# A Mamba-2 block's chunk loop: the old state's products move into the diagonal products' bank

## The chip, the cores and the metric

The kernel runs on one core of a Trainium2 chip, as one program. The metric is device time in microseconds (us), the median of three runs. The core's engines are TensorE (PE in the profile, PEld its weight loads), VectorE (DVE), ScalarE (ACT), GpSimd (POOL) and SyncE (SP), which issues copies.

## The reference

A normalisation, a Mamba-2 mixer, a normalisation with the residual, and then a gated feed-forward block, on 1024 rows of 512. Only the mixer's scan is touched by the change. Cut to that:

```python
Y_diag = jnp.einsum('bclsh,bcshp->bclhp', M, X)            # M = (C.B) * exp(segsum(A_dt))
decay_states = jnp.exp(A_cs[..., -1:] - A_cs)
states = jnp.einsum('bclhn,bclhp->bchpn', B_decay, X)
...
prev_states = new_states[:, :-1]
sdo = jnp.exp(A_cs).transpose(0, 2, 3, 1)
Y_off = jnp.einsum('bclhn,bchpn->bclhp', Cc, prev_states) * sdo[..., None]
y = (Y_diag + Y_off).reshape(b, L, H, P) + D_res
```

There are 128 heads of 64 channels, a state of 128, and 8 chunks of 128 rows. The output of a chunk is the sum of the products inside the chunk (Y_diag) and of the product of C with the state that the earlier chunks left (Y_off), scaled by exp of the running sum of A.

## The kernel before

A prologue normalises the input, projects B, C and dt, and writes tables to HBM: for each chunk and head group the rows of B, C and the masked products C.B (`bcg_scratch`), and three bf16 parts of the running sums. Then come eight head groups (J = 0 to 7), each of two units (q = 0, 1), and after the two units an output projection for the group. A feed-forward stage ends the kernel. All matmuls of projections split their fp32 operands into a high and a low part and take three products for one.

A unit covers 16 heads as four tiles of 128 channels (two heads in each). It projects four tiles, convolves and transposes them, and projects the gate in eight halves of 12 matmuls each: halves 0 to 2 before the chunk loop, halves 3 to 7 (the late ones) inside it. Then the chunk loop runs over c = 0 to 7. Nothing reorders the work: every engine runs the order written in its block, and semaphores tie the engines together.

In a chunk TensorE does, in this order (function `unit` under `block.tensor`):
- the old state's products, state by C, into the bank `YO` (L1448, c > 0);
- the new state's products, B by xdec, into `ST` (L1456, c < 7);
- the sums for chunk c+1 into `D` (L1387), and the sum for exp(A) into `EB` (L1394);
- the diagonal products into `YD` (L1469): eight matmuls with 64 columns, for the two heads of each tile;
- perhaps a late gate half (`FOLLOW`: after chunks 0, 1, 3, 5 and 6).

ScalarE takes the absolute value of the sums in PSUM (L1058), writes their exp to `m_t` in SBUF (L1063) and exp(A) to `edec` (L1068), and empties gate halves (L1080). VectorE does, per chunk: y_off = YO times edec (L1241); state = carried + ST (L1246); hsc += YD (L1251), which frees the bank YD; m_t times the masked products for chunk c+1 (L1194); hsc += y_off (L1258); and at chunks 0, 4 and 7 the low part of a weight tile (L1035, L1039). POOL scales xdec (L1325) and the carried state (L1351).

SP's queue holds the copies in one order. `load_bcg` (L969) fills one of two buffers `bcg[c % 2]`, 768 KB, for chunk c once the diagonal products of chunk c-2 are done (`s_yd`), and w_raw (L964) is loaded ahead of the weight splits. In the prologue `group(g, ...)` issues the loads and stores of group g, and the three stores of `lnd_scratch` (L422) stand between groups 5 and 6.

Of the kernel before, what the change touches and what calls it, by code (L numbers as in the profile page):

```python
# [72 lines left out]
def build(nc, x, w_bcdt, w_main, w_ffn, w_down, bc_par, conv_par, norm_w, dt_bias, a_log,  # L73
          ident_c, tri_c, after_c, ones_c, rows_c, out):
    ctx = ExitStack()
    with ctx:
# [37 lines left out]
        half_st = sb("half_st", [KS, P], BF16)  # L114
        rows_f = sb("rows_f", [KS, 8], F32)
# [175 lines left out]
def prologue(nc, a):  # L291
# [3 lines left out]
    dts_dram, lnd_dram, w_main = a["dts_dram"], a["lnd_dram"], a["w_main"]  # L295
    w_hi, w_lo, w_raw, hb, mv, rstd, eps_t, x_sb, stats = (
        a[n] for n in ("w_hi", "w_lo", "w_raw", "hb", "mv", "rstd", "eps_t", "rows_sb", "stats"))
    sums_mv, sums_st, half_st, rows_f = (a[n] for n in ("sums_mv", "sums_st", "half_st", "rows_f"))
    ctx = ExitStack()
    with ctx:  # L300
# [23 lines left out]
        rest = sb("prest", [HEADS, L], F32)  # L324
        most = sb("pmost", [HEADS, 1], F32)
# [22 lines left out]
        s_scaled, s_lnd, s_lrest, s_lst = sem("scaled"), sem("lnd"), sem("lrest"), sem("lst")  # L348
        s_part, s_parta, s_keep = sem("part"), sem("parta"), sem("keep")
# [7 lines left out]
        with nc.Block() as block:  # L357
            @block.sync
            def _(sp):
# [71 lines left out]
                sp.wait_ge(s_lst, 16 * 3)  # L431
                sp.wait_ge(s_lnb, 1)
# [3 lines left out]
            def _(pool):  # L436
# [7 lines left out]
                pool.tensor_copy(half_st[:, :].rearrange("k (r d) -> k r d", r=2),  # L444
                                 rows_f[:, 6:8].unsqueeze(2).to_broadcast([KS, 2, HD])).then_inc(s_pat, 1)
# [50 lines left out]
            def _(act):  # L496
# [35 lines left out]
                def decays():  # L532
# [12 lines left out]
                    act.wait_ge(s_cum, 3)  # L545
                    act.activation(part[0][:, :], banks(2, 2), ACT.Copy).then_inc(s_parta, 1)
# [54 lines left out]
            def _(dve):  # L601
# [264 lines left out]
def heads(nc, a):  # L866
    w_main, banks = a["w_main"], a["banks"]
    bcg_dram, acs_dram, lnd_dram, dts_dram = a["bcg_dram"], a["acs_dram"], a["lnd_dram"], a["dts_dram"]
    sums_mv, sums_st, half_st, cpar = (a[n] for n in ("sums_mv", "sums_st", "half_st", "cpar"))
# [4 lines left out]
    with ctx:  # L874
# [12 lines left out]
        edec = [sb(f"edec{s}", [P, UC], F32) for s in range(2)]  # L887
# [3 lines left out]
        y_off = sb("y_off", [P, UC], F32)  # L891
# [13 lines left out]
        s_d, s_dabs, s_dexp, s_e, s_eexp, s_m = (sem(n) for n in ("d", "dabs", "dexp", "e", "eexp", "m"))  # L905
# [51 lines left out]
        with nc.Block() as block:  # L957
            @block.sync
            def _(sp):
# [12 lines left out]
                def unit(J, q):  # L972
# [17 lines left out]
                    for n in range(first + UP, first + UT + 3):  # L990
                        load_w(J, n)
# [765 lines left out]
```

## Time and profile before

| | us |
|---|---|
| median of 3 runs | 1994.24 (1993.87 to 1995.03) |
| the profiled execution | 1994.17 |
| its span, first to last instruction | 1992.3 |

| engine | busy us | share of the span |
|---|---|---|
| TensorE | 1908.6 | 96% |
| TensorE weight loads | 1539.9 | 77% |
| VectorE | 1394.7 | 70% |
| ScalarE | 1144.0 | 57% |
| POOL | 513.9 | 26% |

The mean granted clock is 0.993 of full speed. TensorE's busy time is modelled and its matmuls overlap, so the share alone doesn't say how near it is to its peak; what is read instead is the start of one instruction after another, and what an engine waited for. Times below are counted from the first instruction of the span.

### The profile page before, as it was taken

What the parts mean: (1) busy time and instruction counts of PE and PEld (TensorE: products, weight loads), DVE (VectorE), ACT (ScalarE), POOL (GpSimd) and SP (SyncE); (2) the same over time, 40 slices, a digit from 0 to 9 for tenths busy, and PEclk for the clock granted to TensorE, in tenths of its full rate; (3) what the DMA queues carried; (4) which work ended last, traced back from release to release, by engine and by line L of the source; (5) the groups of instructions that cost most, each with busy time, mean ns of one, the idle gap of its engine ahead of it and who ended that gap; (6) DMA issues with size and microseconds to landing.
All of it is one profiled execution on the core that took longest, in us unless ns stands there. A gap on an engine that the chain in (4) does not pass through costs nothing. (4 is left out here: it accounts for less than half of the span.)

```text
span 1992.3 us, 30528 instructions
## 1 busy us (share of the span) xinstructions
PE 1908.6 (96%) x10946; PEld 1539.9 (77%) x10946; DVE 1394.7 (70%) x1646; ACT 1144.0 (57%) x1461; POOL 513.9 (26%) x374
## 2 busy tenths in 40 slices
PE   6899999999999999999999999999999999968997
PEld 5687877887788778877887788778877887757886
DVE  7766687668866786778677867785778577873236
ACT  4544586457645764576467646764676467632233
POOL 1341350135013511351135113511351035200001
PEclk9999999999999999999999999999999999989999
DMA  2364333333333333333333333333333333411122
GB/s 92 101 187 152 114 123 100 98 113 121 99 102 112 114 106 102 112 111 109 101 112 109 112 102 112 109 111 102 112 109 106 102 116 107 151 53 37 48 69 90
DMA packets 102698, 210.90 MB, mean 106 GB/s; under 512 B 14848, under 2 KB 41088, under 8 KB 102592
## 3 DMA queue, kind: packets, MB, share of 16 engines
q1 hardware_dynamic: 100208, 205.37, 32.0%
q0 software_dynamic: 2384, 3.94, 0.6%
q8 instruction: 88, 1.44, 0.3%
q14 instruction: 18, 0.15, 0.0%
HBM read 191.97 MB, written 17.30 MB: 105 GB/s over the span
## 5 line engine op out<-in xcount | busy, mean ns | idle before, releaser
L60 PE MATMUL psum<-xT_hi,w_hi 128*128 128x512 f32 x1336 | 542.7, 406 | 20.2 <-DVE w_lo L1035 10.6
L62 PE MATMUL psum<-xT_hi,w_lo 128*128 128x512 f32 x1336 | 523.4, 392 | 0.0
L61 PE MATMUL psum<-xT_lo,w_hi 128*128 128x512 f32 x1336 | 522.6, 391 | 0.0
L1340 POOL TENSOR_TENSOR hsc<-hb,cpar 128x1024 f32<-128x1024 f32 x64 | 137.3, 2145 | 889.0 <-ACT hb L1128 889.0
L1223 DVE SCALAR_TENSOR_TENSOR hb<-psum,cpar,hb 128x1023 f32<-128x1023 f32 x189 | 242.3, 1282 | 130.7 <-ACT hb L1109 126.2
L60 PEld LDWEIGHTS psum<-xT_hi,w_hi 128*128 128x128 f32 x1336 | 251.7, 188 | 93.6 <-issue 22.9
L62 PEld LDWEIGHTS psum<-xT_hi,w_lo 128*128 128x128 f32 x1336 | 251.6, 188 | 55.0
L61 PEld LDWEIGHTS psum<-xT_lo,w_hi 128*128 128x128 f32 x1336 | 252.1, 189 | 47.6
L1194 DVE TENSOR_TENSOR m_t<-m_t,bcg 128x1024 f32<-128x1024 f32 x128 | 184.1, 1438 | 85.0 <-ACT m_t L1063 84.8
L68 PE MATMUL psum<-w_hi,g_hi 128*128 128x512 f32 x512 | 206.1, 403 | 3.0 <-DVE g_lo L1275 2.6
L70 PE MATMUL psum<-w_hi,g_lo 128*128 128x512 f32 x512 | 202.9, 396 | 0.0
L69 PE MATMUL psum<-w_lo,g_hi 128*128 128x512 f32 x512 | 202.9, 396 | 0.0
L1058 ACT ACTIVATE psum<-psum 128x1024 f32<-128x1024 f32 x128 | 129.5, 1012 | 116.6 <-PE psum L1387 116.6
L1325 POOL TENSOR_TENSOR xdec<-rows_sb,dts 128x512 f32<-128x512 f32 x112 | 140.2, 1260 | 137.8 <-PE psum L1456 132.3
L1028 ACT ACTIVATE w_hi<-w_raw,nwt 128x512 fp32r<-128x512 f32 x128 | 92.3, 721 | 127.3 <-PE psum L70 126.8
L1039 DVE SCALAR_TENSOR_TENSOR w_lo<-w_raw,nwt,w_hi 128x512 fp32r<-128x512 f32 x128 | 96.0, 750 | 95.9 <-ACT w_hi L1028 95.9
L1063 ACT ACTIVATE m_t<-psum,ln_bound 128x1024 f32<-128x1024 f32 x128 | 142.8, 1116 | 10.3
L1469 PEld LDWEIGHTS psum<-m_t,rows_sb 128*64 128x64 f32 x2048 | 109.2, 136 | 49.4 <-issue 33.9
L1035 DVE TENSOR_TENSOR w_lo<-w_raw,w_hi 128x512 fp32r<-128x512 f32 x126 | 122.7, 974 | 35.1 <-ACT w_hi L1025 35.1
L1469 PE MATMUL psum<-m_t,rows_sb 128*64 128x128 f32 x2048 | 140.1, 279 | 0.0
L1080 ACT ACTIVATE gate<-psum 128x512 f32<-128x512 f32 x128 | 76.6, 598 | 110.5 <-PE psum L62 110.5
L1109 ACT ACTIVATE hb<-psum,cpar 128x1024 f32<-128x1024 f32 x63 | 75.9, 1204 | 99.7 <-PE psum L62 86.1
(154 smaller groups left out, 3060.9 us busy)
## 6 DMA issues: line engine op xcount, KB each, us to landing
bcg<-bcg_scratch SPq DMA_DIRECT2D x128, 768.0 KB, 4.3
w_raw<-w_main SPq DMA_DIRECT2D x256, 256.0 KB, 2.6
w_raw<-w_ffn SPq DMA_DIRECT2D x22, 256.0 KB, 2.6
w_raw<-w_down SPq DMA_DIRECT2D x22, 256.0 KB, 2.5
w_raw<-w_bcdt SPq DMA_DIRECT2D x17, 256.0 KB, 3.1
bcg_scratch<-hb SPq DMA_DIRECT2D x8, 512.0 KB, 3.5
bcg_scratch<-pb_st SPq DMA_DIRECT2D x8, 512.0 KB, 3.4
bcg_scratch<-pg_st SPq DMA_DIRECT2D x8, 512.0 KB, 4.6
```

The costliest lines, as they stand in the source:

```text
L60: pe.matmul(out, w_hi[:, w], x_hi[:, kc, cols], start=(kc == 0), stop=False)
L61: pe.matmul(out, w_hi[:, w], x_lo[:, kc, cols], start=False, stop=False)
L62: last = pe.matmul(out, w_lo[:, w], x_hi[:, kc, cols], start=False, stop=(kc == KC - 1))
L68: pe.matmul(out, x_hi[:, rows], w_hi[:, :], start=first, stop=False)
L69: pe.matmul(out, x_hi[:, rows], w_lo[:, :], start=False, stop=False)
L70: return pe.matmul(out, x_lo[:, rows], w_hi[:, :], start=False, stop=final)
L1063: act.activation(m_t[c % 2][:, :, :], D.rearrange("p (r n) -> p r n", r=2), ACT.Exp, bias=a["ln_bound"][:, :], scale=-1.0).then_inc(s_dexp, 1)
L1194: dve.tensor_tensor(v, v, bcg[c % 2][:, :, 2, :].unsqueeze(1).to_broadcast([P, 2, UP, P]), ALU.mult).then_inc(s_m, 1)
L1223: dve.scalar_tensor_tensor(hb[i % 2][:, s:], U[i % 2][:, :L - s], cpar[:, 4 * q + i, TAPS - 1 - s:TAPS - s], hb[i % 2][:, s:], ALU.mult, A ...
L1325: pool.tensor_tensor(pairs(xdec[c % 2][:, :]), pairs(hst[:, c, :]), by_head(0, c, q), ALU.mult).then_inc(s_xdec, 1)
L1340: pool.tensor_tensor(hsc[:, 4 * q + i, :], hb[i % 2][:, :], cpar[:, 4 * q + i, TAPS + 1:TAPS + 2].to_broadcast([P, L]), ALU.mult).then_inc ...
L1469: last = pe.matmul(YD[r * HD:(r + 1) * HD, tok(i)], hst[:, c, x0:x0 + HD], m_t[s][:, r, tok(i)], start=True, stop=True)
```

## The change

- exp(A) is computed once in the prologue for all heads and chunks, and stored to HBM (`ecs_scratch`) by 32 small copies. In the loop `load_ecs` reads a row of 4 KB for chunk c (two heads by four tiles by 128 rows) into all 128 partitions of `cdec[c % 2]`, 512 KB, right behind `load_bcg` on SP's queue, when the products of chunk c-2 are done. VectorE multiplies it in place by C (`decayed_c`).
- The old state's products are then state by cdec, with 64 columns, and add into the diagonal products' bank YD. YO, EB, edec, y_off and their instructions on TensorE, ScalarE and VectorE are gone.
- The banks that are free become a second pair for the sums. `sum_decays` runs two chunks ahead instead of one; ScalarE writes the exp back to PSUM in place, and the decay product reads it there and writes m_t.
- VectorE's order in a chunk becomes: multiply cdec for c+1, state, decay product for c+1, hsc += YD.
- The five late gate halves, 20 steps of three matmuls, are dealt out over the chunks as `STEPS` says.

```diff
+                act.activation(ecs[:, :, :], banks(2, 2).rearrange("p (c t) -> p c t", c=NC), ACT.Exp)\
+                   .then_inc(s_ecs, 1)
                 act.activation(part[0][:, :], banks(2, 2), ACT.Copy).then_inc(s_parta, 1)
...
+                sp.wait_ge(s_ecs, 1)
+                for J in range(G):
+                    for r in range(2):
+                        for q in range(2):
+                            h = 16 * J + 8 * r + 4 * q
+                            sp.dma_start(ecs_dram[J, q, :, r, :, :].rearrange("c i t -> i c t"), ecs[h:h + UP, :, :])\
+                              .then_inc(s_ecst, 16)
                 group(G - 2, 1, True)
...
-        D, EB, YD, YO, ST = banks(2, 2), banks(6), banks(7), banks(0), banks(1)
+        D, ST, YD = [banks(2, 2), banks(0, 2)], banks(6), banks(7)
-        FOLLOW = {0: 3, 1: 4, 3: 5, 5: 6, 6: 7}
+        STEPS = (4, 3, 3, 3, 2, 3, 2, 0)
+        DONE = {0: 3, 2: 4, 3: 5, 5: 6, 6: 7}
...
+                def load_ecs(J, q, c):
+                    wait(sp, s_yd, done8(J, q, c - 1))
+                    sp.dma_start(cdec[c % 2][:, :, :].rearrange("p r n -> p (r n)"),
+                                 ecs_dram[J, q, c].partition_broadcast(P)).then_inc(s_ecs[c % 2], 16)
...
                     for c in range(NC - 2):
                         load_bcg(J, q, c + 2)
+                        load_ecs(J, q, c + 2)
...
+                def decayed_c(J, q, c):
+                    loads = 4 * (2 * J + q) + c // 2 + 1 if c % 2 else 3 * (2 * J + q) + c // 2
+                    dve.wait_ge(s_ecs[c % 2], 16 * loads)
+                    dve.wait_ge(s_bcg[c % 2], 16 * (8 * J + 4 * q + c // 2 + 1))
+                    v = cdec[c % 2][:, :, :].rearrange("p r (i l) -> p r i l", i=UP)
+                    dve.tensor_tensor(v, v, bcg[c % 2][:, :, 1, :].unsqueeze(1).to_broadcast([P, 2, UP, P]),
+                                      ALU.mult).then_inc(s_cd, 1)
...
                         pe.wait_ge(s_m, done8(J, q, c) + 1)
                         if c:
                             pe.wait_ge(s_y1, done8(J, q, c))
+                            pe.wait_ge(s_cd, done7(J, q, c))
                         for i in range(UP):
                             for r in range(2):
                                 x0 = i * P + r * HD
                                 last = pe.matmul(YD[r * HD:(r + 1) * HD, tok(i)], hst[:, c, x0:x0 + HD],
-                                                 m_t[s][:, r, tok(i)], start=True, stop=True)
+                                                 m_t[s][:, r, tok(i)], start=True, stop=(c == 0))
+                            if c:
+                                for r in range(2):
+                                    x0 = i * P + r * HD
+                                    last = pe.matmul(YD[r * HD:(r + 1) * HD, tok(i)], state[s][:, x0:x0 + HD],
+                                                     cdec[s][:, r, tok(i)], start=False, stop=True)
                         last.then_inc(s_yd, 1)
-                        if c in FOLLOW:
-                            gate_half(J, q, FOLLOW[c])
+                        if c + 2 < NC:
+                            sum_decays(J, q, c + 2)
+                        gate_steps(J, q, sum(STEPS[:c]), sum(STEPS[:c + 1]))
```

VectorE, a chunk in the middle of a loop, before. h_yo, h_eexp, h_s, h_carry, h_yd, h_bcg and h_dexp are the semaphores of the old state's products, exp(A), the new state's products, the carried state, the diagonal products, the bcg copies and the exp; lines are those of the kernel before.

```order
L1241 TENSOR_TENSOR y_off<-psum,edec 128x512 [waits h_y2,h_eexp,h_yo]
L1246 TENSOR_TENSOR state<-carried,psum 128x512 [waits h_carry,h_s]
L1251 TENSOR_TENSOR hsc<-hsc,psum 128x4x128 [waits h_yd]
L1194 TENSOR_TENSOR m_t<-m_t,bcg 128x1024 [waits h_bcg1,h_dexp]
L1258 TENSOR_TENSOR hsc<-hsc,y_off 128x4x128 [waits h_t1,h_y1]
```

The same place in the changed kernel, with its own line numbers: L1223 is the multiply of cdec by C (h_ecs is the copy into cdec), L1271 the state, L1212 the decay product, L1278 the sum into hsc.

```order
L1223 TENSOR_TENSOR cdec<-cdec,bcg 128x1024 [waits h_bcg0,h_ecs0]
L1271 TENSOR_TENSOR state<-carried,psum 128x512 [waits h_carry,h_s]
L1212 TENSOR_TENSOR m_t<-psum,bcg 128x1024 [waits h_yd,h_bcg0,h_dexp]
L1278 TENSOR_TENSOR hsc<-hsc,psum 128x4x128 [waits h_yd]
L1223 TENSOR_TENSOR cdec<-cdec,bcg 128x1024 [waits h_bcg1,h_ecs1]
```

The instruction that waits for copies stood fourth and now stands first, so the state, the decay product and the sum into hsc come behind it.

SP's queue in one chunk loop, before: the last copies of a unit, in the order of issue.

```order
L969 DMA bcg<-bcg_scratch 128x1536 x2
L964 DMA w_raw<-w_main 128x512 [waits h_lo] x7
L969 DMA bcg<-bcg_scratch 128x1536 [waits h_yd] x2
L964 DMA w_raw<-w_main 128x512 [waits h_lo]
L969 DMA bcg<-bcg_scratch 128x1536 [waits h_yd] x4
```

And now, for the same stretch (L982 is the bcg copy, L988 the copy into cdec, L977 the weights):

```order
L982 DMA bcg<-bcg_scratch 128x1536 x2
L988 DMA cdec<-ecs_scratch 128x1024
L977 DMA w_raw<-w_main 128x512 [waits h_lo] x7
L982 DMA bcg<-bcg_scratch 128x1536 [waits h_yd]
L988 DMA cdec<-ecs_scratch 128x1024 [waits h_yd]
L982 DMA bcg<-bcg_scratch 128x1536 [waits h_yd]
L988 DMA cdec<-ecs_scratch 128x1024 [waits h_yd]
L977 DMA w_raw<-w_main 128x512 [waits h_lo]
L982 DMA bcg<-bcg_scratch 128x1536 [waits h_yd]
L988 DMA cdec<-ecs_scratch 128x1024 [waits h_yd]
```

Behind every bcg copy for a chunk from 1 on there is now a copy into cdec that waits for the same products.

TensorE, one chunk in the changed kernel (L1482 the new state's products, L1492 the diagonal ones, L1497 the old state's, L1406 the sums):

```order
L1482 MATMUL psum<-xdec,bcg 128x128 [waits h_xdec,h_state,h_bcg1]
L1482 MATMUL psum<-xdec,bcg 128x128 x3
L1492 MATMUL psum<-m_t,rows_sb 64x128 [waits h_cd,h_y1,h_m]
L1492 MATMUL psum<-m_t,rows_sb 64x128
L1497 MATMUL psum<-cdec,state 64x128 x2
L1492 MATMUL psum<-m_t,rows_sb 64x128 x2
L1497 MATMUL psum<-cdec,state 64x128 x2
L1492 MATMUL psum<-m_t,rows_sb 64x128 x2
L1497 MATMUL psum<-cdec,state 64x128 x2
L1492 MATMUL psum<-m_t,rows_sb 64x128 x2
L1497 MATMUL psum<-cdec,state 64x128 x2
L1406 MATMUL psum<-sums_mv,sums_st 128x512 x2
```

The old state's products stood at a chunk's head and waited for the state alone; they now stand two by two between the diagonal products, whose group waits for the multiply (h_cd), the decay product (h_m) and the sum into hsc (h_y1). The sums stand behind the group, not ahead of it.

## Rows read from the trace of the kernel before

**Rows 1.** The page, engines' busy time; then TensorE's longest wait inside the groups (--waits).

```profile
PE 1908.6 (96%) x10946; PEld 1539.9 (77%) x10946; DVE 1394.7 (70%) x1646; ACT 1144.0 (57%) x1461; POOL 513.9 (26%) x374
...
PE psum L60 <- DVE w_lo L1035: 10.6, 16, 2.0
```

**Rows 2.** Timeline, TensorE, one chunk loop: start us, us, engine, line, operation, xcount.

```profile
679.45 1.13 PE L1456 MATMUL psum<-xdec,bcg 128*128 128x128 f32 x8
...
687.60 1.09 PE L1469 MATMUL psum<-m_t,rows_sb 128*64 128x128 f32 x16
688.62 0.50 PE L60 MATMUL psum<-xT_hi,w_hi 128*128 128x512 f32 x1
...
691.48 1.05 PE L1448 MATMUL psum<-bcg,state 128*128 128x128 f32 x8
692.37 1.06 PE L1456 MATMUL psum<-xdec,bcg 128*128 128x128 f32 x8
...
703.44 0.59 PE L1387 MATMUL psum<-sums_mv,sums_st 128*128 128x512 bf16 x2
703.87 0.38 PE L1394 MATMUL psum<-sums_mv,half_st 128*128 128x512 bf16 x1
704.18 1.09 PE L1469 MATMUL psum<-m_t,rows_sb 128*64 128x128 f32 x16
...
718.13 1.05 PE L1448 MATMUL psum<-bcg,state 128*128 128x128 f32 x8
719.11 1.09 PE L1469 MATMUL psum<-m_t,rows_sb 128*64 128x128 f32 x16
```

**Rows 3.** Timeline, VectorE, the same loop; last, a group by line (--lines).

```profile
684.52 1.69 DVE L1194 TENSOR_TENSOR m_t<-m_t,bcg 128x1024 f32<-128x1024 f32 x1 [1.48 <-ACT m_t L1063]
...
691.13 1.89 DVE L1194 TENSOR_TENSOR m_t<-m_t,bcg 128x1024 f32<-128x1024 f32 x1
...
696.14 1.23 DVE L1194 TENSOR_TENSOR m_t<-m_t,bcg 128x1024 f32<-128x1024 f32 x1 [0.31 <-ACT m_t L1063]
697.28 1.56 DVE L1258 TENSOR_TENSOR hsc<-hsc,y_off 128x512 f32<-128x512 f32 x1
...
699.59 0.68 DVE L1246 TENSOR_TENSOR state<-carried,psum 128x512 f32<-128x512 f32 x1
...
705.32 0.69 DVE L1251 TENSOR_TENSOR hsc<-hsc,psum 128x512 f32<-128x512 f32 x1 [0.82 <-PE psum L1469]
...
L724 DVE TENSOR_TENSOR pg_st<-psum,tri 128x1024 f32<-128x1024 f32 x8 | 9.7, 1217 | 2.7 <-PE psum L828 2.7
```

**Rows 4.** Timeline, POOL, the same loop.

```profile
690.88 1.05 POOL L1351 TENSOR_TENSOR carried<-state,dts 128x512 f32<-128x512 f32 x1
```

**Rows 5.** Copies: line L969, a timeline row, issues with KB and us to landing.

```profile
DMA to landing us min/median/max: 4.1/4.3/6.1
...
688.73 0.34 SPq L969 DMA_DIRECT2D bcg<-bcg_scratch  x1
...
bcg<-bcg_scratch SPq DMA_DIRECT2D x2, 768.0 KB, 5.2
...
ones<-ones_c SPq DMA_DIRECT2D x1, 64.0 KB, 4.6
palog<-a_log SPq DMA_DIRECT2D x1, 64.0 KB, 5.1
```

**Rows 6.** Timelines of the prologue and the loop's first copies; last, a wait of TensorE.

```profile
141.70 0.46 SPq L394 DMA_DIRECT2D w_raw<-w_bcdt  x1
...
181.04 0.98 SPq L986 DMA_DIRECT2D sums_st<-lnd_scratch  x3
...
153.47 0.69 DVE L492 TENSOR_TENSOR w_lo<-w_raw,w_hi 128x512 fp32r<-128x512 f32 x1 [1.64 <-ACT w_hi L477]
...
154.78 0.48 PE L60 MATMUL psum<-xT_hi,w_hi 128*128 128x512 f32 x1
...
PE psum L828 <- DVE prest L680: 1.6, 1, 1.6
```

More of the change, by code:

```diff
@@ L677, in cumulate @@
                 def cumulate():
+                    dve.wait_ge(s_ecs, 1)
                     dve.wait_ge(s_parta, 1)
@@ L886, in heads @@
         m_t = [sb(f"m_t{s}", [P, 2, UC], F32) for s in range(2)]
-        edec = [sb(f"edec{s}", [P, UC], F32) for s in range(2)]
+        cdec = [sb(f"cdec{s}", [P, 2, UC], F32) for s in range(2)]
         xdec = [sb(f"xdec{s}", [P, UC], F32) for s in range(2)]
@@ L1386, in sum_decays @@
                     for r in range(2):
-                        last = pe.matmul(banks(2 + r), sums_st[:, r, tok(c)], sums_mv[:, :, tok(c)],
-                                         start=True, stop=True)
+                        last = pe.matmul(D[c % 2][:, r * BANK:(r + 1) * BANK], sums_st[:, r, tok(c)],
+                                         sums_mv[:, :, tok(c)], start=True, stop=True)
                     last.then_inc(s_d, 1)
-                def sum_starts(J, q, c):
-                    wait(pe, s_eexp, done7(J, q, c - 1))
-                    pe.matmul(EB, half_st[:, :], sums_mv[:, :, tok(c)], start=True, stop=True).then_inc(s_e, 1)
                 def hs_tile(J, q, i):
@@ L1421, in gate_half, with gate_steps @@
                     last.then_inc(s_mm if s else s_g, 1)
+                def gate_steps(J, q, low, high):
+                    for step in range(low, high):
+                        j, kc = 3 + step // KC, step % KC
+                        n, s = UT * q + UP + j // 2, j % 2
+                        cols = slice(s * BANK, (s + 1) * BANK)
+                        w = slice(kc * P, (kc + 1) * P)
+                        if kc == 0:
+                            pe.wait_ge(s_gev, done8(J, q, j) - 1)
+                            pe.wait_ge(s_lo, JW * J + n + 1)
+                        pe.matmul(GATE[s], w_hi[n % 2][:, w], xT_hi[:, kc, cols], start=(kc == 0), stop=False)
+                        pe.matmul(GATE[s], w_hi[n % 2][:, w], xT_lo[:, kc, cols], start=False, stop=False)
+                        last = pe.matmul(GATE[s], w_lo[n % 2][:, w], xT_hi[:, kc, cols], start=False,
+                                         stop=(kc == KC - 1))
+                        if kc == KC - 1:
+                            last.then_inc(s_mm if s else s_g, 1)
                 def unit(J, q, started):
@@ L1430, in unit @@
                             pe.wait_ge(s_sums, 16 * 10 * (2 * J + q + 1))
-                            wait(pe, s_dexp, done8(J, q, 0))
+                            wait(pe, s_m, done8(J, q, 0))
                             if q == 0:
@@ L1445, in unit @@
                             pe.wait_ge(s_state, done7(J, q, c))
-                            wait(pe, s_t1, done7(J, q, c - 1))
-                            for i in range(UP):
-                                last = pe.matmul(YO[:, tok(i)], state[s][:, tok(i)], b[:, i, 1, :],
-                                                 start=True, stop=True)
-                            last.then_inc(s_yo, 1)
-                        else:
-                            pe.wait_ge(s_tev, tile4(J, q, UP))
                         if c < NC - 1:
@@ L1728 @@
     k = np.arange(P)
-    rows = np.zeros((KS, 8), np.float32)
+    rows = np.zeros((KS, 6), np.float32)
     for part in range(3):
@@ L1736 @@
                 rows[row, 4 + r] = 1.0
-                rows[row, 6 + r] = 1.0
     arrays = {
```

89 lines of the change are left out of this document (39 added, 50 removed).

## The prediction

> **What bounds the kernel now.** I read the engines' shares first: TensorE is busy in 96% of the span, and its longest wait in the head groups is 10.6 us over sixteen places [rows 1]. So in the chunk loops TensorE sets the time, and the other engines only have to stay ahead of it. Then I read TensorE's rows of one chunk loop (the third group, second unit). It runs from 679.45 to the end of chunk 7's diagonal products, 719.11 + 1.09 = 720.20: 40.75 us with nothing idle in between [rows 2]. There are sixteen such loops (8 groups x 2 units), and I take them as alike. One piece after another: chunk 2 starts with the old state's products at 691.48 and the new state's at 692.37, so 0.89 each; the two sums take 0.43 (703.44 to 703.87), exp(A)'s own sum 0.31 (to 704.18), the diagonal products 1.02 until the next instruction (687.60 to 688.62) and 1.09 until their last end; a late gate half of 12 matmuls takes 2.86 (688.62 to 691.48); a product group before a diagonal group takes 0.98 (718.13 to 719.11) [rows 2]. Next come VectorE's rows of the same loop [rows 3] and the copies [rows 5]: they are hidden now, and the question is whether they stay so.
>
> **What TensorE saves.** Per chunk 1 to 7 the 0.89 of old-state products go, and eight 64-column products join the diagonal group. No row shows a group of sixteen, so it is bounded: nothing extra if all ran beside the first eight, 2 x 0.89 = 1.78 if none paired. The eight diagonal products, half as wide, take 1.02 where four full ones take 0.89, so they do run in pairs; I take 0.89, and the group becomes 1.91, or 1.98 to its last end. What is really saved is exp(A)'s sum, 0.31, per chunk. Dealing the halves out costs nothing by the same matmul price (nine take 2.15, six 1.43). Added up without any wait, from the end of chunk 1's products to the end of chunk 7's: chunk 1 leaves sums and nine steps, 2.58; chunks 2, 3 and 5 take 0.98 + 1.91 + 2.58 = 5.47 each; chunk 4, with six steps, 4.75; chunk 6, with six and no sums, 4.32; chunk 7 1.98: 30.1, where before it was 720.20 - 688.69 = 31.5.
>
> **What stands before chunk 2.** Before: 688.69 - 679.45 = 9.24. After: sums for chunk 1 0.43, state 0.98, diagonal 1.02, sums 0.43, gate half 2.86, state 0.98, products 1.98: 8.68, a gain of 0.56 in first units. In second units ScalarE has squares ahead of chunk 1's exp, and VectorE's product stands at 684.52 after a wait for it [rows 3]; it ends then 1.2 later, and the sum into hsc and the products follow: 0.3 gain.
>
> **The new chain.** The copy that fills cdec for chunk c+2 may only start when chunk c's products are done, since they read the same buffer; bcg's copy, waiting for the same, stands ahead of it on SP's queue. On VectorE the new multiply (cdec by C) is the first instruction of a chunk and waits for both copies; behind it stand, in order, the state, the decay product and the sum into hsc. The sum into hsc empties the bank that the next products need. So from the end of chunk c's products to the end of chunk c+2's there is one chain:
> - SP issues: products end at 688.69, copy at 688.73, 0.04 [rows 2, 5].
> - bcg lands: 4.3 after its issue [rows 5]. The second copy: a pair of bcg copies issued together has median 5.2, so its second one takes about 6.0, issued 0.4 later, and lands 2.0 after the first for 768 KB; for cdec's 512 KB two thirds of that, 1.3. Together 5.6. Bounds: 4.3 (it lands with the first) and 6.3 (as dear as 768 KB). I take 5.6, nearest to the pair.
> - VectorE starts, 0.05 (products end 688.69 on TensorE; such a start is seen at 705.32, behind 704.18 + 1.09 [rows 2, 3]). Multiply: as the old decay product, 1.23 alone, 1.14 until the next one starts [rows 3]. State 0.68, less the same overlap, 0.59. Decay product, now reading PSUM: 1.22 by the PSUM row of that shape, so 1.14. Sum into hsc 0.69. Together 3.56.
> - TensorE starts, 0.05, and runs the products, 1.98.
> Sum: 0.04 + 5.6 + 0.05 + 3.56 + 0.05 + 1.98 = 11.28. Three such steps lead from chunk 1 to chunk 7: 33.8, against 30.1 of work and 31.5 before. So TensorE will wait in the loop: in each odd chunk some, most before chunk 7, where there is the least of its own work to cover the chain (chunk 5 to 7: 0.43 + 2.15 + 0.98 + 1.91 + 1.43 + 1.98 = 8.9 of 11.3, 2.4 of wait). Per unit: +2.3 - 0.56 = +1.74 in first units, +2.3 - 0.3 = +2.0 in second ones; 8 x 3.74 = +29.9.
>
> On VectorE the swap is even: the old state's multiply and sum of 512 columns each go, a 1024-column multiply comes; before, it had the same amount to do, but none of it waited for a copy younger than a chunk. ScalarE loses the 512-column exp; it isn't late in either kernel. The decay product shows 1.23 with POOL still and 1.89 with POOL's carried running at 690.88 beside it [rows 3, 4]. In the chain the new multiply starts about 5.7 after the products' end, when POOL's xdec is long done, so I take 1.23; if the two met, each step would be 0.66 longer, 3 x 16 x 0.66 = 32. The Trainium skill (SBUF — State Buffer, Who interferes with whom) has a VectorE instruction with two SBUF inputs and a GpSimd one that reads SBUF exclude each other for the whole instruction. By that rule the decay product, whose input moves to PSUM, gets out of POOL's way, and the new multiply gets into it; the sum would be 2027 if they miss each other and 2059 if they meet.
>
> **The prologue.** 32 small copies of the new table stand in SP's queue ahead of the last projection weights, whose copy left at 141.70. Three such small ones took 0.98 [rows 6], so 32 take 10.5, and the weights leave at 152. They land 2.6 later and need a split: before, the split's low half ran at 153.47 and TensorE began with it at 154.78 [rows 6]. So TensorE waits about 2. One more exp of 1024 columns on ScalarE lengthens a wait that is already there (1.6, [rows 6]). I take 3; none at all and 5 are the bounds.
>
> Sum: the profiled execution took 1994.17, its span is 1992.3, and the runs' median 1994.24, so no correction. 1994.2 + 29.9 + 3 = **2027**.
>
> **Rivals.**
> 1. The second copy rides in the first one's gaps and lands by 4.4. A step is then 10.1, below TensorE's own work except in the last: 30.1 - 8.9 + 10.1 = 31.3, so -0.2 - 0.43 per unit, 16 times, +3: **1987**. With no wait at all it would be 16 x (-1.4 - 0.43) + 3: 1968. For it: the 1.3 rests on one kind of row, the pair's. Against it: that pair's second copy does land later [rows 5]. Chance 0.17.
> 2. The two balance: the copy lands at about 4.9, a step is 10.6, the loop is as long as before within 0.2 us, 1990 to 1998. Chance 0.07.
> 3. Slower still, by one mechanism: all 128 rows of the copy read the same 4 KB of HBM and come at half speed, 1.3 more per step, 48 steps: **2089**. Against it: the only broadcast copy, palog, landed in 5.1, beside 4.6 for an ordinary one of its size issued just before [rows 5]. The Trainium skill (DMA: Bandwidth & Descriptors, Latency and other measured facts) has copies with an aliased row pitch fall to 103 GB/s, which for 512 KB would be 5.1 instead of 1.3, and by that rule the time would be about 2210, an estimate from the page's figure; no row here shows it. Chance 0.07 for this rival, and 0.05 that POOL is met throughout (2059) or that the products don't pair (+0.89 per step, 2070).
> 4. The forecast, 2008 to 2056 with landings of 5.2 to 6.2 after bcg's issue: 0.64.
>
> **How the numbers follow.** A run of this kernel can tell some 0.2%, 4 us, from no change. Faster 0.17, same 0.07, slower 0.64 + 0.12 = 0.76. The range reaches down to rival 1 and up past the meeting with POOL: 1984 to 2062, leaving the no-wait case and the slow copies outside.
>
> **What would show it.** In the changed profile: TensorE waits at the diagonal products' line, released by VectorE's sum into hsc, longest before chunk 7; VectorE idle ahead of the cdec multiply, released by the DMA into cdec, nearly once a chunk; that copy landing about 5.2 after its own issue (0.4 after bcg's); the product group 1.9 long; the loop about 42.5 long. It would be wrong if cdec lands by 4.9 after bcg's issue, if TensorE's waits sit at the state's products instead, or if the loop is under 40.75.

## The result and the profile after

The changed kernel takes 2045.52 us (median, 2044.19 to 2048.69), against 1994.09 before: a ratio of 1.0259, interval 1.0246 to 1.0271. It is slower, as forecast, but by 51 us instead of 33. The profiled execution took 2044.19 with a span of 2042.4, 50.1 more than before.

First the page after: the engines' busy line and the two copies of the loop (KB each, median us to landing). The busy line answers to the one of [rows 1].

```profile
PE 1888.1 (92%) x11730; PEld 1537.7 (75%) x11730; DVE 1327.3 (65%) x1534; ACT 1080.8 (53%) x1350; POOL 499.6 (24%) x373
...
bcg<-bcg_scratch SPq DMA_DIRECT2D x128, 768.0 KB, 4.4
...
cdec<-ecs_scratch SPq DMA_DIRECT2D x112, 512.0 KB, 5.2
```

TensorE is busy for 20 us less than before and idle for 70 us more. Next the waits of TensorE, then those of VectorE (us in total, times, longest):

```profile
PE psum L1492 <- issue: 34.9, 69, 0.6
PE psum L1492 <- DVE hsc L1278: 26.9, 16, 2.7
...
DVE cdec L1223 <- DMA cdec<-ecs_scratch: 151.3, 90, 3.7
```

Line 1492 is the diagonal products. Sixteen of their waits, the one before chunk 7 in each loop, are put down to VectorE's sum into hsc; TensorE starts 0.26 us after that sum ends. The other 69 are called "issue", which means that the profile names no releaser; in each of them TensorE starts 0.10 us after the same sum, as in the two timelines below. By chunk, 47 of the 85 waits stand before chunks 2, 4 and 6 (26.6 us), 16 before chunk 7 (26.9), 13 before chunk 5 (4.9), 8 before chunk 1 of second units (3.0) and one before chunk 3.

The loops measured from the first matmul of chunk 0's new state to the end of chunk 7's products, mean of eight each in the profiled run, with what else makes up the span:

| us | before | after | |
|---|---|---|---|
| start of the first loop | 202.72 | 211.06 | +8.3 |
| loop, first units | 40.60 | 42.43 | 8 x 1.83 |
| loop, second units | 40.73 | 43.51 | 8 x 2.78 |
| from a first unit's loop to the second's | 35.83 | 36.12 | 8 x 0.29 |
| from a group's last loop to the next group | 82.99 | 83.33 | 7 x 0.34 |
| after the last loop | 271.4 | 271.6 | +0.3 |

The two rows between loops hold the sums for chunk 1, 0.45, which now stand ahead of the loop. Together +50.2: the loops with these sums are 42 us of it (0.45 for the first loop among them), the rest of the prologue 7.9.

**One link of the chain.** Timeline rows of the loop that [rows 2, 3] show of before, which now starts at 699.76; from chunk 3's last product to chunk 5's, in order of time: TensorE, SP twice, VectorE four times, TensorE twice.

```profile
719.67 0.39 PE L1497 MATMUL psum<-cdec,state 128*64 128x128 f32 x4
...
720.10 0.34 SPq L982 DMA_DIRECT2D bcg<-bcg_scratch  x1
720.63 0.60 SPq L988 DMA_DIRECT2D cdec<-ecs_scratch  x1
...
725.61 1.23 DVE L1223 TENSOR_TENSOR cdec<-cdec,bcg 128x1024 f32<-128x1024 f32 x1 [1.50 <-DMA cdec<-ecs_scratch]
726.75 0.68 DVE L1271 TENSOR_TENSOR state<-carried,psum 128x512 f32<-128x512 f32 x1
727.35 1.22 DVE L1212 TENSOR_TENSOR m_t<-psum,bcg 128x1024 f32<-128x1024 f32 x1
728.48 0.68 DVE L1278 TENSOR_TENSOR hsc<-hsc,psum 128x512 f32<-128x512 f32 x1
...
729.26 0.44 PE L1492 MATMUL psum<-m_t,rows_sb 128*64 128x128 f32 x4 [0.28 <-issue]
...
730.81 0.42 PE L1497 MATMUL psum<-cdec,state 128*64 128x128 f32 x4
```

The products end at 720.06. The copies leave at 720.10 and 720.63, the second has landed when VectorE starts at 725.61, the sum into hsc ends at 729.16, TensorE starts 0.10 later, and the products end at 731.23: 11.17 us, where the prediction has 11.28. Ahead of chunk 7, where the prediction has the longest wait, TensorE's row in the same loop is this:

```profile
741.85 0.44 PE L1492 MATMUL psum<-m_t,rows_sb 128*64 128x128 f32 x4 [2.54 <-DVE hsc L1278]
```

In this loop the copy for chunk 7 came late (the last section has it); the sixteen waits there are 1.7 us on average, where the prediction has 2.4.

**The link that was left out.** The prediction begins its chain at chunk 1. The same buffers link chunk 0 to chunk 2. Same loop, TensorE's products of chunk 0, SP, POOL, VectorE, and chunk 2's products:

```profile
700.74 1.10 PE L1492 MATMUL psum<-m_t,rows_sb 128*64 128x128 f32 x16
...
701.16 0.33 SPq L977 DMA_DIRECT2D w_raw<-w_main  x1
701.88 0.34 SPq L982 DMA_DIRECT2D bcg<-bcg_scratch  x1
702.40 0.33 SPq L988 DMA_DIRECT2D cdec<-ecs_scratch  x1
...
707.69 1.51 POOL L1371 TENSOR_TENSOR carried<-state,dts 128x512 f32<-128x512 f32 x1
709.17 2.04 POOL L1345 TENSOR_TENSOR xdec<-rows_sb,dts 128x512 f32<-128x512 f32 x1
...
707.53 0.76 DVE L1056 TENSOR_TENSOR w_lo<-w_raw,w_hi 128x512 fp32r<-128x512 f32 x1 [1.25 <-ACT w_hi L1046]
708.21 2.08 DVE L1223 TENSOR_TENSOR cdec<-cdec,bcg 128x1024 f32<-128x1024 f32 x1
...
712.71 0.44 PE L1492 MATMUL psum<-m_t,rows_sb 128*64 128x128 f32 x4 [0.60 <-issue]
```

From 701.84 to 714.68: 12.84. In first units the late copy sets this link: with a weight copy 0.7 us ahead of the pair, cdec lands 6.1 us after its issue in the median, where it is 5.0 in the links behind (that the weight copy is the reason was not tested). In second units the multiply also stands behind a weight split and meets POOL: 2.08 instead of 1.23 here, and 1.4 to 2.1 in the eight. The delay is chunk 3's too, since its products come behind chunk 2's on TensorE. The Trainium skill (SBUF — State Buffer, Who interferes with whom) has a VectorE instruction with two SBUF inputs and a GpSimd one that reads SBUF exclude each other. The trace agrees: carried ends at 709.20, 1.09 before the multiply does, and xdec, begun at 709.17, takes 2.04 and ends 0.92 after it. But they meet in this link of second units, not in every link.

Links of the trace in us, mean of eight units each (first units, second units):

| products of chunk | 0 to 2 | 1 to 3 | 3 to 5 | 5 to 7 | 1 to 7 |
|---|---|---|---|---|---|
| prediction | left out | 11.28 | 11.28 | 11.28 | 33.8 |
| after | 12.34, 12.94 | 11.73, 11.84 | 11.23, 11.20 | 11.34, 11.88 | 34.3, 34.9 |

**The prologue.** SP's rows, then TensorE's, then a table by stage (us of the stage, busy time and instructions of each engine, granted clock, DMA share, GB/s):

```profile
143.62 12.69 SPq L431 DMA_DIRECT2D ecs_scratch<-pecs  x32
156.35 0.38 SPq L396 DMA_DIRECT2D w_raw<-w_bcdt  x1
...
160.50 0.80 PE L60 MATMUL psum<-xT_hi,w_hi 128*128 128x512 f32 x1 [3.56 <-DVE w_lo L500]
...
157.00:160.50 3.50, 0.00 (x1) 0.00 (x1) 0.69 (x1) 1.41 (x2) 0.00 (x0) 0.88 0.79 232
160.50:164.00 3.50, 3.50 (x8) 2.81 (x9) 3.08 (x3) 1.34 (x2) 0.00 (x0) 0.50 1.00 279
164.00:166.00 2.00, 2.00 (x6) 1.53 (x5) 1.89 (x2) 1.06 (x1) 0.00 (x0) 0.50 0.92 276
166.00:168.00 2.00, 2.00 (x9) 1.62 (x9) 0.00 (x0) 0.00 (x0) 0.00 (x0) 0.87 1.10 334
```

The 32 stores take 12.69 instead of 10.5, the weights' copy leaves at 156.35, TensorE waits 3.56, and then the granted clock is 0.50, its lower level of 1.2 GHz, for 5.5 us: (5.5 x 0.50) + (2 x 0.13) = 3.0 us of work lost beside the wait. Before, the same matmuls ran at 1.00.

### The profile page after: what moved, and what is told of

It is laid out like the page before. It is cut to its first block and busy times, and to the rows that moved or that the text cites. A ratio compares the mean times of both kernels' runs of the same rounds, so it can differ in the third digit from the quotient of the medians.

```text
span 2042.4 us, 31983 instructions
## 1 busy us (share of the span) xinstructions
PE 1888.1 (92%) x11730; PEld 1537.7 (75%) x11730; DVE 1327.3 (65%) x1534; ACT 1080.8 (53%) x1350; POOL 499.6 (24%) x373
## 3 DMA queue, kind: packets, MB, share of 16 engines
q1 hardware_dynamic: 117488, 264.63, 39.2%
## 5 line engine op out<-in xcount | busy, mean ns | idle before, releaser
L60 PE MATMUL psum<-xT_hi,w_hi 128*128 128x512 f32 x1016 | 411.0, 405 | 24.1 <-DVE w_lo L1056 10.5
L62 PE MATMUL psum<-xT_hi,w_lo 128*128 128x512 f32 x1016 | 399.2, 393 | 0.0
L61 PE MATMUL psum<-xT_lo,w_hi 128*128 128x512 f32 x1016 | 399.0, 393 | 0.0
L1492 PE MATMUL psum<-m_t,rows_sb 128*64 128x128 f32 x2048 | 205.6, 278 | 61.9 <-issue 34.9
L60 PEld LDWEIGHTS psum<-xT_hi,w_hi 128*128 128x128 f32 x1016 | 192.6, 190 | 74.3 <-DVE hb L1251 14.4
L1223 DVE TENSOR_TENSOR cdec<-cdec,bcg 128x1024 f32<-128x1024 f32 x112 | 144.4, 1289 | 151.4 <-DMA cdec<-ecs_scratch 151.3
L62 PEld LDWEIGHTS psum<-xT_hi,w_lo 128*128 128x128 f32 x1016 | 192.7, 190 | 42.1
L61 PEld LDWEIGHTS psum<-xT_lo,w_hi 128*128 128x128 f32 x1016 | 192.9, 190 | 37.6
L1212 DVE TENSOR_TENSOR m_t<-psum,bcg 128x1024 f32<-128x1024 f32 x128 | 156.1, 1219 | 67.5 <-ACT psum L1083 67.5
L1492 PEld LDWEIGHTS psum<-m_t,rows_sb 128*64 128x64 f32 x2048 | 131.5, 137 | 84.9 <-issue 43.8
L1497 PE MATMUL psum<-cdec,state 128*64 128x128 f32 x1792 | 185.0, 273 | 0.0
L1371 POOL TENSOR_TENSOR carried<-state,dts 128x512 f32<-128x512 f32 x96 | 104.8, 1092 | 251.5 <-DVE state L1271 248.0
```

What stands on the lines that cost most here:

```text
L60: pe.matmul(out, w_hi[:, w], x_hi[:, kc, cols], start=(kc == 0), stop=False)
L61: pe.matmul(out, w_hi[:, w], x_lo[:, kc, cols], start=False, stop=False)
L62: last = pe.matmul(out, w_lo[:, w], x_hi[:, kc, cols], start=False, stop=(kc == KC - 1))
L1212: dve.tensor_tensor(m_t[c % 2][:, :, :].rearrange("p r (i l) -> p r i l", i=UP), D[c % 2].rearrange("p (r i l) -> p r i l", r=2, i=UP), bc ...
L1223: dve.tensor_tensor(v, v, bcg[c % 2][:, :, 1, :].unsqueeze(1).to_broadcast([P, 2, UP, P]), ALU.mult).then_inc(s_cd, 1)
L1492: last = pe.matmul(YD[r * HD:(r + 1) * HD, tok(i)], hst[:, c, x0:x0 + HD], m_t[s][:, r, tok(i)], start=True, stop=(c == 0))
```

## The experiments

All times are medians with a ratio to the kernel before; loops are means of the profiled run, as above.

| run | time | ratio, interval | first loop starts | loop, first / second units |
|---|---|---|---|---|
| changed kernel | 2045.5 | 1.0259, 1.0246 to 1.0271 | 211.1 | 42.4 / 43.5 |
| multiply last | 2009.8 | 1.0074, 1.0057 to 1.0091 | 210.5 | 38.7 / 43.5 |
| third cdec buffer | 2003.1 | 1.0042, 1.0028 to 1.0056 | 211.3 | 39.2 / 41.4 |
| stores late | 2046.9 | 1.0261, 1.0244 to 1.0278 | 211.9 | 42.4 / 43.8 |
| multiply last, stores late | 2013.3 | 1.0099, 1.0082 to 1.0116 | 211.4 | 38.8 / 43.3 |
| one store | 2044.9 | 1.0247, 1.0224 to 1.0270 | 206.3 | 43.1 / 43.7 |
| first at the head, rest last | 1991.2 | 0.9987, 0.9976 to 0.9999 | 210.8 | 38.7 / 40.8 |
| that, one store, step moved | 1988.7 | 0.9980, 0.9969 to 0.9992 | 206.9 | 38.6 / 40.8 |
| early second copy | 2042.6 | 1.0248, 1.0228 to 1.0268 | 212.4 | 41.9 / 43.9 |
| split late as well | 1985.1 | 0.9957, 0.9943 to 0.9971 | 204.9 | 38.7 / 40.4 |
| no exp(A) | 1967.2 | 0.9861, 0.9846 to 0.9876 | 210.1 | 37.9 / 38.5 |

**Multiply last** (VectorE, each chunk):

```diff
-                        if c + 1 < NC:
-                            decayed_c(J, q, c + 1)
                         if c < NC - 1:
                             dve.wait_ge(s_s, done7(J, q, c + 1))
...
                         dve.tensor_tensor(y, y, YD.rearrange("p (i l) -> p i l", i=UP), ALU.add)\
                            .then_inc(s_y1, 1)
+                        if c + 1 < NC:
+                            decayed_c(J, q, c + 1)
```

> The multiply of exp(A) by C moves on VectorE from the head of a chunk to behind the sum into hsc. Theory A (the loops are long because the copy into cdec, the multiply, the state, the decay product and the sum into hsc stand in one line between two groups of products, a link of 11.2 us in the changed kernel's trace): state, decay product and sum, 2.4 us, leave the link, which becomes 8.8; TensorE's own work between the same two groups is 10.9, so its waits go, but for about 0.6 before chunk 7, where sum and multiply (0.7 + 1.2) stand behind chunk 6's products beside 1.4 us of gate steps. Products of chunk 1 to those of chunk 7: 30.7 instead of 34.6, 16 units: 2045.5 - 62 = about 1983. Theory B (the two copies, not what stands behind them, are too slow for a chunk of 5.5 us; with a faster TensorE they land later): only part comes back, 2005 to 2025. Theory C (the longer group of products or the sums two chunks ahead cost TensorE itself the time): 2040 to 2046.

First units did what theory A says: 38.7, with every link at TensorE's own pace up to chunk 6. Theory C falls with that. Second units stayed at 43.5, so the time is 27 us over the 1983: a wait that A did not foresee took the place of the old one. VectorE, POOL and TensorE in the loop that starts at 689.04:

```profile
693.75 1.22 DVE L1212 TENSOR_TENSOR m_t<-psum,bcg 128x1024 f32<-128x1024 f32 x1 [2.86 <-ACT psum L1083]
694.89 0.68 DVE L1276 TENSOR_TENSOR hsc<-hsc,psum 128x512 f32<-128x512 f32 x1
695.48 2.21 DVE L1223 TENSOR_TENSOR cdec<-cdec,bcg 128x1024 f32<-128x1024 f32 x1
...
694.25 2.36 POOL L1351 TENSOR_TENSOR sq_acc<-sq_acc,gate 128x1024 f32<-128x1024 f32 x1
...
697.84 0.47 PE L1492 MATMUL psum<-m_t,rows_sb 128*64 128x128 f32 x4 [2.55 <-DVE cdec L1223]
```

In chunk 0 of a second unit VectorE waits 2.86 for ScalarE's exp of chunk 1. The multiply filled that hole when it stood at the head; now it comes behind it, and beside POOL's sum of squares.

**Third cdec buffer**, the copy a chunk earlier, VectorE's order as changed:

```diff
-        cdec = [sb(f"cdec{s}", [P, 2, UC], F32) for s in range(2)]
+        cdec = [sb(f"cdec{s}", [P, 2, UC], F32) for s in range(3)]
...
-                    wait(sp, s_yd, done8(J, q, c - 1))
+                    wait(sp, s_yd, done8(J, q, max(c - 2, 0)))
...
-                        load_ecs(J, q, c + 2)
+                        if c + 3 < NC:
+                            load_ecs(J, q, c + 3)
```

> cdec gets a third buffer and its copy is issued a chunk earlier; VectorE's order stays as in the changed kernel. Theory A: the multiply then waits for bcg alone, which lands 4.3 us after its issue instead of 5.6 for the pair: a link of 0.03 + 4.3 + 3.6 + 0.1 + 2.0 = 9.9 us, below TensorE's own 10.9 except in the last one, with 8.9, which leaves a wait of 1.0: products of chunk 1 to those of chunk 7 31.1 instead of 34.6, 2045.5 - 16 x 3.5 = about 1990. Theory B (the queue is too slow for both copies in a chunk): the earlier copy holds up the next bcg by as much, 2030 to 2045. Theory C: 2040 to 2046.

First units: chunk 1 to 7 in 31.05, where A expects 31.1. VectorE's wait ahead of the multiply is now for bcg, and smaller (the group of the page):

```profile
L1225 DVE TENSOR_TENSOR cdec<-cdec,bcg 128x1024 f32<-128x1024 f32 x112 | 151.1, 1349 | 93.6 <-DMA bcg<-bcg_scratch 92.9
```

So the copy into cdec was the late one, and the queue has room for both copies in a chunk, against theory B. Second units take 32.8 from chunk 1 to 7: their link 0 to 2 is still 12.94, as POOL and the weight split set it there, and the last one is 10.85 instead of 9.9. That is the 13 us to the 1990.

**Stores late**: the 32 stores behind the last projection weights.

```diff
                         store_bg(g - 1)
+                    if not tiles:
+                        store_ecs()
```

> The 32 small stores of the exp(A) table go behind the last projection weights' copies, into a stretch in which the queue issues nothing for 6 us and later for 4. Theory A (the prologue's 7.9 us are: 1.0 of exp ahead of the split, 1.7 of half clock near 98 us, and 5.2 from the stores holding the weights back: a wait of 3.6 us and then 5.5 us at half the granted clock): the 5.2 come back, 2040.3, and the granted clock between 157 and 170 us stays at 1.0. Rival: the stores then hold up the first copies of the head loops by as much, 2045.

The rival holds. SP's, ScalarE's and TensorE's rows:

```profile
163.92 12.68 SPq L399 DMA_DIRECT2D ecs_scratch<-pecs  x32
...
184.28 0.63 ACT L1050 ACTIVATE w_hi<-w_raw 128x512 fp32r<-128x512 f32 x1 [10.71 <-PEq L359]
...
185.85 0.76 PE L60 MATMUL psum<-xT_hi,w_hi 128*128 128x512 f32 x1 [8.13 <-DVE w_lo L1060]
```

The wait near 160 is gone, and one of 8.1 (2.0 before, [rows 1]) stands at the border of prologue and loops, which waits for the last store. Moved, the stores cost the same.

**Multiply last and stores late** together, the two edits above:

> Both: the multiply behind the sum into hsc, and the stores behind the last weights' copies. Theory A, the two gains added: about 1983 - 5 = 1978, under the kernel before by 0.8%. Theory B: 2000 to 2020. Theory C: 2035 to 2041.

It gave the loops of the one and the prologue of the other, so it fell as far short as they did.

**One store**: the table's rows in the order of its partitions, so that one copy holds them all.

```diff
-ecs_dram = nc.dram_tensor("ecs_scratch", (G, 2, NC, 2, UP, P), F32, kind="Internal").ap()
+ecs_dram = nc.dram_tensor("ecs_scratch", (NC, G, 2, 2, UP, P), F32, kind="Internal").ap()
...
-                for J in range(G):
-                    for r in range(2):
-                        for q in range(2):
...
+                sp.dma_start(ecs_dram.rearrange("c J r q i t -> (J r q i) c t"), ecs[:, :, :]).then_inc(s_ecst, 16)
```

> The table of exp(A) is laid out in HBM so that one copy stores it instead of 32; the load of a chunk then reads 2 KB pieces instead of 4 KB ones. Theory A (32 issues of 0.4 us on one queue are what the prologue pays, wherever they stand): the weights' copy leaves near 144.5 us, TensorE's wait of 3.6 us and the half clock after it go, and nothing is late at the prologue's end: first chunk loop at 206 us instead of 211, 2045.5 - 5 = 2040. The loops stay as long as they are, if the load costs the same in 2 KB pieces. Rival (the loop's copy gets slower by its smaller pieces): each link longer by what the landing of 5.0 us grows, 3 links x 16 units, +24 for 0.5 us.

The prologue did as expected: the first loop starts at 206.28, 4.8 earlier, and in the stretch of the half clock the granted clock is 1.00.

```profile
145.04 0.46 SPq L427 DMA_DIRECT2D ecs_scratch<-pecs  x1
145.55 0.82 SPq L396 DMA_DIRECT2D w_raw<-w_bcdt  x1
...
160.50:166.00 5.50, 4.42 (x23) 3.30 (x21) 4.88 (x5) 2.43 (x4) 0.00 (x0) 1.00 0.47 144
```

The time did not follow: the loops of the profiled run are 0.7 and 0.2 longer (8 x 0.9 = 7), with a median landing of 5.3 instead of 5.2 and a latest one of 7.6 instead of 7.1. Its runs lie from 2037.99 to 2047.88, and whether the 2 KB pieces or single late copies did it stays open, and so does what one store is worth in the time.

**First at the head, rest last**: the multiply for chunk 1 at the head of chunk 0, the others behind the sum into hsc.

```diff
-                        if c + 1 < NC:
-                            decayed_c(J, q, c + 1)
+                        if c == 0:
+                            decayed_c(J, q, 1)
...
                            .then_inc(s_y1, 1)
+                        if c and c + 1 < NC:
+                            decayed_c(J, q, c + 1)
```

> The multiply for chunk 1 stays at the head of chunk 0, as in the changed kernel; those of chunks 2 to 7 stand behind the sum into hsc. Theory A (the second units of the run with every multiply behind the sum, 43.5 us against 38.7 of the first units, are long because there the exp of chunk 1 is late and the multiply stands behind it): products of chunk 1 end at 8.6 us after the loop's start again instead of 11.6, and second units take about 39.2: 2009.8 - 8 x 4.2 = 1976. Rival (second units are long because POOL's xdec and carried meet the multiply): 1995 to 2005.

Chunk 1's products end 8.58 after the loop's start again, as A says, and the kernel is as fast as the one before. But second units take 40.8, not 39.2. Two waits are left in them, at 696.35 and 722.17 in the loop that starts at 683.18 (TensorE, and VectorE's rows ahead of each):

```profile
692.65 0.69 DVE L1271 TENSOR_TENSOR state<-carried,psum 128x512 f32<-128x512 f32 x1 [0.95 <-POOL carried L1373]
...
696.35 0.44 PE L1494 MATMUL psum<-m_t,rows_sb 128*64 128x128 f32 x4 [1.08 <-DVE cdec L1223]
...
717.59 0.69 DVE L1297 TENSOR_TENSOR g_lo<-hsc,g_hi 128x512 fp32r<-128x512 f32 x1 [0.89 <-ACT g_hi L1175]
...
722.17 0.44 PE L1494 MATMUL psum<-m_t,rows_sb 128*64 128x128 f32 x4 [1.35 <-DVE cdec L1223]
```

The first waits for POOL's carried, which stands behind its sums of squares. The second has a split for the next products (g_lo, 717.59) in VectorE's line; in six of the eight second units the multiply then starts without a gap, and in the other two, this loop among them, it still waits for a late copy into cdec (0.2 and 0.5).

**That, one store, and a gate step moved** from chunk 5 to chunk 6:

```diff
-STEPS = (4, 3, 3, 3, 2, 3, 2, 0)
+STEPS = (4, 3, 3, 3, 2, 2, 3, 0)
```

> The last one, with one store, and with one gate step moved from chunk 5 to chunk 6 (steps 4, 3, 3, 3, 2, 2, 3, 0). Theory A: the prologue gives 5, and the 0.6 us that TensorE waits before chunk 7, behind the sum and the multiply, are covered by the step's 0.7: 1976 - 5 - 10 = 1961, 1.6% under the kernel before. Rival (the wait before chunk 7 is the copy's landing, so that a step there covers nothing): 1971.

It is 0.2% under the kernel before, at the edge of what the runs can tell, but the step gave 0.1 us per first unit (38.70 to 38.57), not 0.6: chunk 6's products end 0.5 earlier (33.9 after the loop's start, not 34.4) and chunk 7's don't, so the wait only moved. It is a copy that holds chunk 7, as the rival has it, but in first units it is bcg's, and cdec has landed 0.3 to 0.5 before its multiply in seven of the eight. VectorE in the loop that starts at 405.82, decay product, sum into hsc and multiply:

```profile
439.19 1.23 DVE L1207 TENSOR_TENSOR m_t<-psum,bcg 128x1024 f32<-128x1024 f32 x1 [0.70 <-DMA bcg<-bcg_scratch]
440.32 0.68 DVE L1273 TENSOR_TENSOR hsc<-hsc,psum 128x512 f32<-128x512 f32 x1
440.92 1.22 DVE L1218 TENSOR_TENSOR cdec<-cdec,bcg 128x1024 f32<-128x1024 f32 x1
```

The decay product for chunk 7 waits for the masked products in bcg, which were ordered when chunk 5's products ended; the sum and the multiply follow without a gap. So with the multiply last a second chain is the longest, bcg's copy, decay product, sum and multiply: 9.4 from chunk 5's products to chunk 7's, against TensorE's 8.9. Of the 18 us to the rival's 1971, about 13 are the second units (40.8, where 39.2 was expected).

**Early second copy**, in the changed kernel:

```diff
                     load_ecs(J, q, 1)
+                    load_ecs(J, q, 2)
...
                         load_bcg(J, q, c + 2)
-                        load_ecs(J, q, c + 2)
+                        if c:
+                            load_ecs(J, q, c + 2)
```

> The changed kernel with the copy into cdec for chunk 2 issued at the unit's start (its buffer is free there, as chunk 0 uses none). Theory A (the link from chunk 0's products to chunk 2's, 12.6 us, is why the one from chunk 1's to chunk 3's takes 11.8 instead of 11.2): in first units the link becomes 11.3 and chunk 1's 11.2, 0.5 us each; in second units the multiply still stands behind a weight split and beside POOL, and nothing changes: 2045.5 - 4 = 2041, seen in the trace of the loops more than in the time. Rival (the 11.8 has another cause): 2045.

In first units the link 0 to 2 is 11.50 (12.34), the link 1 to 3 is 11.22 (11.73), and 1 to 7 is 33.8 on average (34.3): what the prediction had for three links. Second units stay at 12.94 and 11.83, and their later links came out 0.4 longer. So in first units the late chunk 2 is what lengthens the link 1 to 3. The time, 2.9 us lower, agrees with the 4 but lies within what single runs differ by.

**Split late as well**, the run with the moved step and:

```diff
-                        if q and c in (5, 6):
-                            product_lo(J, c - 5)
+                        if q and c in (6, 7):
+                            product_lo(J, c - 6)
```

> The run with one store and the moved step, and on VectorE, in second units, the two low halves of the group's first products (0.7 us each, the first behind a 0.9 us wait for ScalarE) move one chunk later, behind the multiply for chunk 7 and behind the last sum into hsc. Theory A (in second units they stand ahead of chunk 7's state, decay product, sum and multiply, so that TensorE waits 1.4 us before chunk 7's products): second units 39.7 us instead of 40.8, 1988.7 - 8 x 1.1 = 1980. Rival (cdec's copy, which lands as late as 6.4 us in some of these chunks, sets that wait): 1985 to 1989.

Second units take 40.4 instead of 40.8, six of the eight 39.8 to 40.3: part of A's gain. The time is the rival's, but its cause isn't seen: cdec landed 0.2 to 0.5 before its multiply in all sixteen loops, and what VectorE waits for is bcg's copy, ahead of the decay product (0.5 to 2.1 in each). By that the link 5 to 7 is 9.8 in second units and 9.7 in first ones, over TensorE's 8.9. In second units 1.05 before chunk 2, the wait for POOL's carried, is left as well. It is faster than the kernel before by 0.43%, the most that was found in a kernel with the whole computation.

**No exp(A)**: the copy into cdec and its multiply are gone, and the old state's products take C as it is. The factor exp(A) is missing in the result, so this kernel only tells a price.

```diff
-                        load_ecs(J, q, c + 2)
...
-                            decayed_c(J, q, c + 1)
...
-                                                     cdec[s][:, r, tok(i)], start=False, stop=True)
+                                                     b[:, i, 1, :], start=False, stop=True)
```

> The changed kernel without its copy into cdec and without the multiply: the old state's products take C as it is, so the factor exp(A) is left out of them. Everything else stays: products into one bank, sums two chunks ahead, halves dealt out. It tells what these parts are worth when the copy and the multiply cost nothing. Theory A: the link is bcg's landing 4.3 + state, decay product and sum 2.4 + 0.2 + 2.0 = 8.9 us, beside TensorE's 10.9 and, in the last link, 8.9: no wait is left, loops of 38.1 us in first units and 38.6 in second ones, 2045.5 - 8 x 9.2 = 1972; the prologue keeps its 7.9. Theory C (sums two chunks ahead, the longer group and the dealing cost TensorE time of their own): loops of 41 us or more, 2020 to 2040.

The loops are theory A's: 37.9 and 38.5, with no wait before chunk 7. All else of the change is in this kernel, and it is 27 us faster than the one before. The page's busy line shows TensorE nearly as busy in us as in the changed kernel, without the idle time:

```profile
PE 1877.9 (96%) x11730; PEld 1538.6 (78%) x11730; DVE 1198.1 (61%) x1422; ACT 1080.4 (55%) x1350; POOL 481.6 (24%) x373
```

The copy and its multiply therefore cost 2045.5 - 1967.2 = 78 us in the changed kernel, against 27 that the rest gives.

## Why the prediction came out as it did

- **What bounds it, before and after**: right in the line, the releaser and the longest place, chunk 7; wrong in the others. The prediction has "in each odd chunk some"; the trace has one wait in sixteen loops before chunk 3 and 47 in 48 before chunks 2, 4 and 6. The chain of the even chunks, which it didn't follow, is as tight as that of the odd ones.
- **TensorE's own work**: right. Chunk 1 to 7 without waits is 29.8 in both kinds of units of the kernel without exp(A); the prediction has 30.1 (its terms add up to 30.04). The products' group takes 1.97, the prediction says 1.98, so the half-wide products do pair.
- **The start**: right. Sums and loop start to chunk 1's products: 0.45 + 8.14 and 0.45 + 8.58, against 8.68 and 8.94.
- **The link**: right in all terms but a small one. The copy is issued 0.04 after the products and cdec has landed 5.5 after that; VectorE takes 3.55 and the products 1.97; the smallest links are 11.08. TensorE's start behind the sum is 0.10, and 0.26 before chunk 7, where the prediction has 0.05. The term that no row showed, from bcg's landing to cdec's, was worked out as 1.3 from the pair in [rows 5]; in these links bcg lands 4.25 after its issue in the median and cdec 5.5, 1.3 later.
- **How many links**: here it failed. "Three such steps lead from chunk 1 to chunk 7: 33.8" leaves out the link from chunk 0 to chunk 2, which the same buffers make. It takes 12.3 and 12.9, since its copies land late and, in second units, a weight split and POOL stand in the multiply's way; chunk 2's products are then so late that chunk 3's come 0.5 later than their own chain asks. That this link does it is shown for first units, by the run with the early second copy; for second units it is read from the rows. Two loops of the eight second units add most of the rest: their copies into cdec for chunk 7 land 6.2 and 6.6 after their issue, and the link 5 to 7 takes 12.6 and 13.8 (in the second the lower clock of the last section is 0.85 of it). Chunk 1 to 7 is 34.3 and 34.9: 8 x (0.5 + 1.1) = 13 us, the larger part of what the forecast lacks; the prologue's 4.9 is nearly all the rest. Two smaller errors cancel by luck: the loops before are 40.60 and 40.73 and not 40.75 each, 1.4 in all, and between the loops 2.0 less is spent, the sums aside.
- **POOL**: the prediction took the multiply to be clear of it (1.23), because the xdec is long done by then. That holds in all links but the first one of second units.
- **The prologue**: the term was 3, bounds 0 and 5, and it measured 7.9. The stores took 2.2 more than worked out from three others, TensorE's waits in that stretch came out 3.1 longer and not 2 (3.6 and 0.7 for splits, where before there were 0.9 for ScalarE and 0.2 for a split), and the half clock behind them, 3.0, was not thought of. The exp came at its price: the wait that was 1.6 [rows 6] is now 2.6. A second stretch of lower clock near 98 us, at 0.81, 0.50 and 0.83 from 97 to 103 in steps of 2 us where before it was 1.00, is 1.7 more; what brought it is open, since the wait ahead of it, 2.38, is in both traces. These are 8.8, less 0.7 by which this execution was ahead at 62 us.
- **The rivals**: a landing in the first copy's gaps and a half-speed broadcast are both excluded by cdec's landing, 5.5 after bcg's issue in the links: the one asks for 4.4 and the other for 6.9. POOL is met in one link of a second unit and not throughout, and the products pair. The Trainium skill (DMA: Bandwidth & Descriptors, Latency and other measured facts) has copies with a row pitch of 4 or 8 MiB at 103 GB/s; at that rate the copy would have landed some 4 us later, an estimate from the page's figure, and the trace shows none of it for 128 reads of the same 4 KB.

## What to carry to other kernels

When a copy into a double buffer waits for the work that frees it, and everything behind it on the consuming engine waits too, walk the chain from the first buffer use of a loop, both parities, and not from where it first looks tight: one late link is handed on by the engine's program order. Put the instruction that waits for the youngest data last in its engine's line, unless there is a hole ahead of it that it fills; the copy and its multiply, 78 us at the head of the line, cost 24 after such a move. When it has moved, look for the next chain: here it is the older copy, bcg's, with all that stands between it and the products. Many small stores on a queue should become one by the layout of what they store, which started the first loop 4.8 earlier; moved elsewhere in the queue they cost as much.

## What the runs showed of the hardware that was not expected

- In the prologue TensorE stood still for 3.56 us, and the granted clock was 0.88 in that stretch and 0.50 in the next 5.5. In the loops a wait of 2.54 ahead of chunk 7 was followed by no fall, and one of 2.72 in the loop at 1314 by 0.69 and 0.64, stretches that have both levels in them. Its products then took 2.8 instead of 1.97:

```profile
1356.83 0.44 PE L1492 MATMUL psum<-m_t,rows_sb 128*64 128x128 f32 x4 [2.72 <-DVE hsc L1278]
...
1357.00:1359.00 2.00, 2.00 (x29) 2.00 (x28) 0.17 (x1) 1.99 (x3) 0.00 (x0) 0.69 0.00 0
1359.00:1362.00 3.00, 3.00 (x14) 2.25 (x11) 2.32 (x3) 0.18 (x1) 0.00 (x0) 0.64 0.00 0
```

- Issuing the copy into cdec takes SP 0.33 us in the median, but 1.04 and 1.28 for two of the 112, and these two landed 6.2 and 6.6 us after their issue instead of 5.0; one that took 0.94 landed after 5.3. The issue ahead of chunk 7 in the loop at 699.76, and the copies of that stretch (KB, us to landing):

```profile
731.78 1.04 SPq L988 DMA_DIRECT2D cdec<-ecs_scratch  x1
...
cdec<-ecs_scratch SPq DMA_DIRECT2D x1, 512.0 KB, 6.2
```
